# Expert results stored by slot with SyncE and gathered back by token, in both expert stages

**Trace summary.** How to read it: one execution, slowest core, us unless ns; L and a number is a source line. 1 busy time by engine, 2 the same in 40 slices (tenths; PEclk the granted TensorE clock), 3 DMA queues, 4 the chain that set the end, 5 groups by cost and what they waited for, 6 DMA issues and landing times.

```text
span 343.4 us, 7398 instructions
## 1 busy us (share of the span) xinstructions
PE 249.8 (73%) x2338; PEld 185.4 (54%) x2339; DVE 214.0 (62%) x613; ACT 139.0 (40%) x329; POOL 185.7 (54%) x293
## 2 busy tenths in 40 slices
PE   0741599998806937896999999999771189988850
PEld 0740599887703614443555555554660189977740
DVE  3649266555539976763888888756637736555424
ACT  1552144333203940153676767677420034433310
POOL 1402757777714211174786877786510567777750
PEclk9999999999975985558999999999865569999995
DMA  7980111112140477673121220000310011112218
GB/s 227 406 284 0 46 40 57 47 53 54 48 137 3 143 212 231 206 237 126 51 71 43 81 97 3 6 3 3 93 31 0 13 43 55 55 48 53 53 39 244
DMA packets 32529, 31.28 MB, mean 91 GB/s; under 512 B 3121, under 2 KB 28082, under 8 KB 32498
## 3 DMA queue, kind: packets, MB, share of 16 engines
q1 hardware_dynamic: 29494, 24.82, 22.2%
q0 software_dynamic: 2944, 6.04, 6.3%
q10 hardware_dynamic: 60, 0.02, 0.0%
HBM read 18.22 MB, written 12.45 MB: 89 GB/s over the span
## 4 chain that ended last, share of the span: by engine, by line
PE 38%; DVE 22%; DMA 13%; POOL 13%; issue 8%; ACT 2%; SPq 2%; ACTq 0%; POOLq 0%; DVEq 0%
PE bank L1037 6%; POOL arena L425 6%; POOL y_d L431 5%; PE bank L1048 5%; DVE mh L897 5%; DMA y_d<-ys_sb,tok_s 5%; PE bank L1187 4%; PE bank L1123 4%; DMA arena<-xn_d,tok_g 4%; PE bank L1129 3%; PE bank L1209 3%; PE bank L1004 3%; DMA ks<-sp_d 2%; DVE arena L779 2%; PE bank L1145 2%
## 5 line engine op out<-in xcount | busy, mean ns | idle before, releaser
L626 ACT ACTIVATE arena<-bank 128x512 f32<-128x512 f32 x96 | 55.7, 599 | 33.1 <-PE bank L1145 33.0
L425 POOL DMA_INDIRECT arena<-xn_d,tok_g x46 | 45.2, 983 | 20.3 <-issue 12.5
L431 POOL DMA_INDIRECT y_d<-ys_sb,tok_s x46 | 45.8, 995 | 17.9 <-issue 10.7
L1037 PE MATMUL bank<-xsT,arena 128*128 128x128 f32 x368 | 53.5, 292 | 0.9 <-DVE arena L816 0.7
L1048 PE MATMUL bank<-experts,arena 128*128 x368 | 51.7, 284 | 0.1
L1037 PEld LDWEIGHTS bank<-xsT,arena 128*128 128x128 f32 x368 | 48.0, 204 | 3.4 <-ACT xsT L540 0.9
L897 DVE TENSOR_REDUCE mh<-bank 128x2 f32<-128x512 f32 x64 | 42.3, 686 | 11.1 <-PE bank L1129 11.0
L1048 PEld LDWEIGHTS bank<-experts,arena 128*128 128x128 f32 x368 | 45.6, 194 | 1.8 <-issue 0.5
L492 POOL TENSOR_SCALAR_AFFINE_SELECT arena<-arena 128x512 f32<-128x512 f32 x64 | 40.4, 638 | 9.6 <-ACT arena L626 9.0
L1123 PE MATMUL bank<-cb 64*128 64x128 bf16 (+1 forms) x192 | 33.4, 266 | 15.0 <-DMA ks<-sp_d 7.2
L546 ACT ACTIVATE arena<-bank,arena 128x128 f32<-128x128 f32 x92 | 28.8, 364 | 37.3 <-PE bank L1037 37.3
(11 more groups left out here) (116 smaller groups left out, 359.6 us busy)
## 6 DMA issues: line engine op xcount, KB each, us to landing
sp_d<-spl SPq DMA_DIRECT2D x32, 192.0 KB, 3.8
experts<-in_experts SPq DMA_DIRECT2D x8, 578.0 KB, 9.0
qz<-sp_d SPq DMA_DIRECT2D x16, 192.0 KB
ks<-sp_d SPq DMA_DIRECT2D x16, 192.0 KB
xn_d<-xn SPq DMA_DIRECT2D x8, 256.0 KB, 4.5
arena<-y_d SPq DMA_DIRECT2D x8, 256.0 KB, 3.3
x<-in_x SPq DMA_DIRECT2D x4, 256.0 KB, 4.8
out<-x SPq DMA_DIRECT2D x4, 256.0 KB, 2.4
```

The source lines that it names most:

```text
L425: pool.indirect_dma_start(xs_sb[:, t % RING, :], None, xn_d[:, :], bass.IndirectOffsetOnAxis(ap=tok_g[:, t:t + 1], axis=0)).then_inc(e_xs[ ...
L431: pool.indirect_dma_start(y_d[:, :], bass.IndirectOffsetOnAxis(ap=tok_s[:, t:t + 1], axis=0), ys_sb[:, t % OUT, :], None).then_inc(e_st[f] ...
L626: act.activation(pT[:, g % 2, u, :], bank[2 + u % 2][:, :], ACT.Exp, scale=SCALE).then_inc(a_e, 1)
L1037: mm = pe.matmul(bank[2 + 2 * (k % 2) + c // 2][:, (c % 2) * P:(c % 2 + 1) * P], ew[:, k % WRING, c * P:(c + 1) * P], xsT[:, k % 2, :], st ...
```

**Timings so far.**

- time, median of 3 runs: 344.37 us (342.87 to 345.03)
- the profiled execution: time, span in the profile: 345.76 us, 343.4 us
- busy share PE, DVE, ACT, POOL: 73%, 62%, 40%, 54%
- 46 gathers on POOL (L425): 45.2 us busy, mean 983 ns
- 46 scatters on POOL (L431): 45.8 us busy, mean 995 ns
- stage one: first and last result on DVE (L823) start at: 44.52 us, 94.21 us
- stage two: first and last result on DVE (L823) start at: 281.17 us, 330.70 us
- end: 16 scaled adds (L848): 336.32 us, 4.29 us long
- granted TensorE clock, 54 to 82 us and 290 to 321 us: 1.00, 1.00

**Task.**

```python
# x: 8 x 256 x 128 float32; 8 experts, hidden size 512; 16 heads of 8
def ffn(x):                                  # top-1 mixture of experts
    probs = softmax(x @ w_gate + b_gate)
    route_p, route_idx = max(probs), argmax(probs)
    h = relu(einsum('nd,edm->enm', x, W1) + b1)
    y = einsum('enm,emd->end', h, W2) + b2
    return y[route_idx, arange(n)] * route_p
x = x + 0.5 * ffn(layernorm(x))
x = x + attn(layernorm(x))                   # causal attention, RMS norm inside
x = x + 0.5 * ffn(layernorm(x))
```

**Change tried.** The scatter in the expert loop is gone. SyncE stores every sorted result tile to `ysort_d` in slot order. After a stage, GpSimd waits for all 23 stores and gathers each of the 16 token tiles back by the slot number (`sloti`) of its tokens. In stage one these gathers stand between the layernorm pieces (`ln_scale`) of GpSimd's queue, and the combine of the last block moves behind the first block's `quad_rest` and `quad_v` in VectorE's queue. In stage two all sixteen stand at the end.

```diff
@@ tensors
-        sloti = sb("sloti", [P, NT], I32)
-        tilei = sb("tilei", [P, NT], I32)
+        sloti = sb("sloti", [P, NT], U32)
+        tilei = sb("tilei", [P, NT], U32)
-        y_d = nc.dram_tensor("y_d", [NOTOK + NS * P, D], F32, kind="Internal").ap()
+        ysort_d = nc.dram_tensor("ysort_d", [NS * P, D], F32, kind="Internal").ap()
@@ SyncE
-            def y_loads(f):
-                for k in range(OUT):
-                    sp.wait_ge(e_st[f][k], 16 * ((NS - k + OUT - 1) // OUT))
-                for q in range(NQ):
-                    sp.dma_start(yg[:, 4 * q:4 * q + 4, :], tok_view(y_d, q)).then_inc(y_ld[f][q], 16)
+            def sorted_stores(f):
+
+                for t in range(NS):
+                    sp.wait_ge(e_yc[f], t + 1)
+                    sp.dma_start(ysort_d[t * P:(t + 1) * P, :], ys_sb[:, t % OUT, :]).then_inc(e_st[f][t % OUT], 16)
...
-            y_loads(0)
+            sorted_stores(0)
...
-            y_loads(1)
+            sorted_stores(1)
@@ GpSimd
-                def scatter(t):
-                    pool.wait_ge(e_yc[f], t + 1)
-                    pool.indirect_dma_start(y_d[:, :], bass.IndirectOffsetOnAxis(ap=tok_s[:, t:t + 1], axis=0),
-                                            ys_sb[:, t % OUT, :], None).then_inc(e_st[f][t % OUT], 16)
-
...
-                pool.wait_ge(r_tok[f], 2)
+                pool.wait_ge(r_tok[f], 1)
                for t in range(AHEAD):
                    gather(t)
                for t in range(NS):
                    if t + AHEAD < NS:
                        gather(t + AHEAD)
-                    scatter(t)
...
-            for q in range(NQ):
-                ln_scale(1, q)
+            def y_gathers(f, q, first=0, last=4):
+
+                for t in range(4 * q + first, 4 * q + last):
+                    pool.indirect_dma_start(yg[:, t, :], None, ysort_d[:, :],
+                                            bass.IndirectOffsetOnAxis(ap=sloti[:, t:t + 1], axis=0)
+                                            ).then_inc(y_quad[1][q] if f else y_row[t] if q == 0 else y_quad[0][q - 1], 16)
+
+            def all_stored(f):
+                for k in range(OUT):
+                    pool.wait_ge(e_st[f][k], 16 * ((NS - k + OUT - 1) // OUT))
+            all_stored(0)
+            y_gathers(0, 0)
+            y_gathers(0, 1)
+            ln_scale(1, 0)
+            y_gathers(0, 2)
+            ln_scale(1, 1)
+            y_gathers(0, 3, 0, 2)
+            ln_scale(1, 2)
+            y_gathers(0, 3, 2, 4)
+            ln_scale(1, 3)
...
             expert_tiles(1)
+            all_stored(1)
+            for q in range(NQ):
+                y_gathers(1, q)
@@ VectorE
-                dve.tensor_copy(tok_s[:, :], tokf[:, :]).then_inc(r_tok[f], 1)
...
             def combine(f, q):
-                dve.wait_ge(y_ld[f][q], 16)
+                if f == 1:
+                    dve.wait_ge(y_quad[1][q], 64)
+                elif q > 0:
+                    dve.wait_ge(y_quad[0][q - 1], 64)
                 for t in range(4 * q, 4 * q + 4):
+                    if f == 0 and q == 0:
+                        dve.wait_ge(y_row[t], 16)
                     i1 = dve.scalar_tensor_tensor(x[:, t, :], yg[:, t, :], pr[:, t:t + 1], x[:, t, :],
                                                   ALU.mult, ALU.add)
...
-            for q in range(NQ):
+            for q in range(3):
                 combine(0, q)
                 ln_stats(1, q)
                 if q > 0:
                     ln_apply(1, q - 1)
             quad_rest(0)
+            quad_v(0)
+            combine(0, 3)
+            ln_stats(1, 3)
+            quad_split3(0)
+            ln_apply(1, 2)
+            quad_rest(1)
+            quad_v(1)
             ln_apply(1, 3)
-            quad_v(0)
-            quad_split3(0)
-            for q in range(1, NQ):
+            quad_split3(1)
+            for q in range(2, NQ):
                 quad_rest(q)
                 quad_v(q)
                 quad_split3(q)
```

More of the change, by code:

```diff
@@ L252, in build @@
         e_st = [sems(f"out_scattered{f}_", OUT) for f in range(2)]
-        y_ld = [sems(f"y_loaded{f}_", NQ) for f in range(2)]
+        y_row = sems("y_tile_gathered", 4)
+        y_quad = [sems(f"y_quad_gathered{f}_", NQ - 1 + f) for f in range(2)]
         comb = sems("combined", 2)
```

**Effect.** Change in run time: +3.5%.

The changed kernel takes 359.2 us (median of 10 runs, 354.95 to 361.83) against 345.69 us before (10 runs of the same calls, 342.87 to 348.95). These medians stand 13.5 us apart. Some executions fall in a slower state of the chip, so every ratio here is taken from the fast executions alone, while the medians are over all of them. The ratio is 1.035, with a 95% interval of 1.030 to 1.040: slower by about 12 us. The profiled executions span 355.2 and 343.4 us, 11.8 us apart.

The account below looks back on a forecast made before the run. It took GpSimd to bound each expert stage before, and TensorE once the 23 scatters went. 344.4 + 9 (stage two) + 3 (attention start) = 356 us, 80% range 349 to 361; slower by over 1% given 92%.

Parts of the forecast that it names:

- the one term that was too small: Start of attention, after stage one's gathers: 3 us of delay, with the 8 us saved in stage one spent before it.
- TensorE as the new limit of the loops: Expert loops of both stages: without scatters TensorE limits at 1.89 us per tile, last results 8 us earlier.
- The 2.5 us a tile: Expert loops before the change: GpSimd's gather of 0.95 us, 0.30 us before it, and a scatter of the same length.
- The tail of stage two: Kernel end: last store 2.2 us after its result, sixteen gathers at 1.25, landing about 3, adds 1.1, output 2.8 us.
- The net of stage two: Stage two with its tail: output at 352.2 against 343.4 us, 9 us slower despite the last result coming 8 us earlier.
- The gathers in stage one: Behind stage one: gathers from 88.5 to about 113 us, last rows near 115, first split store from 114.95 to about 118.
- The way to the other side: Stage one's saved 8 us reach attention nearly whole: 345 us, or 343 with faster gathers; faster by over 1% given 3%.
- a sum of 12 us: Whole kernel: 9 us slower from stage two plus 3 us of delay at attention, added to 344.4 us.

**Why the prediction was right, and the one term that was too small.**

The forecast was 356 us, 349 to 361, slower; 359.2 us was measured, a ratio of 1.035 (1.030 to 1.040) to before. The main cause of the slowdown is the end of the kernel: sixteen indirect gathers, issued by GpSimd one every 1.25 us behind the last expert store of stage two, with only VectorE's scaled adds beside them. With the change in stage two alone, the kernel took 354.56 us against 344.4; with those sixteen gathers replaced by four plain loads (rows left in slot order) the whole changed kernel took 341.22 us.

- **TensorE as the new limit of the loops: right.** The forecast had 1.89 us per tile once the scatters leave GpSimd, and last results 8 us earlier. In the change 22 tiles took 42.1 us, 1.92 each, against 49.5; the last result of stage one started 7.1 us earlier, and stage two's loop was 7.4 us shorter. The 2.5 us a tile that it gave GpSimd before are too many: a tile took 2.25 us (49.5 by 22), with six of the 23 token gathers done ahead of the loop; the sum did not use that figure.
- **The tail of stage two: right.** The forecast let the last store land 2.2 us after its result, then sixteen gathers at 1.25 us, about 3 us to land, 1.1 us of adds and 2.8 us of output, together 29.4 us. Measured were 28.9 us, of which the gathers' starts alone span 18.7 (328.86 to 347.58). Two small terms cancel: the last gather's rows were there 1.5 us after its issue ended and not 3, and 4.0 us passed after the last add and not 2.8. With eight of the sixteen gathers replaced by two plain loads the tail was 19.6 us, 1.2 us less for each one left out. The net of stage two was forecast at +9 and came to +8.8 in the traces and +10.2 when timed alone (354.56 us against 344.4). The Trainium skill, DMA: Bandwidth & Descriptors, section "Anatomy of one DMA — SWDGE (gpsimd) path", puts a fixed cost of about 2.0 us on each DMA, most of it completion. By that rule a gather is there some 2.15 us after its issue (an estimate from the page's fit for 64 KB); the trace has 2.44 from its start for the last one. That time is paid once here: each gather starts 1.25 us after the one before, while that one is still in flight for 2.44, and what repeats is the 1.25 us on GpSimd.
- **The gathers in stage one: the instants came out near the forecast, the term in the sum was too small.** The adds of the last block were forecast near 115 us, the first split store near 118, the delay of attention at 3 us. Measured: 115.25, 118.56, and 3.5 us (the first exponential at 149.1 against 145.6). But with stage two put back, so that the change stood in stage one alone, the kernel took 350.75 us against 344.4: 6.35 us, and the term was 3. What it left out goes with TensorE's clock behind a stage whose bursts and pauses have moved. In the kernel before, the granted clock was back at full rate from 165 us; in the change from 171; in the run of stage one alone it was 0.80 between 174 and 177. In all three TensorE had stood idle once for 2.7 to 3.3 us early in attention, and ran at half rate (1.2 of 2.4 GHz) for about 4, 6 and 13 us behind that pause. In the run of stage one alone attention began 1.5 us late and its exponentials then took 99.6 us instead of 95.7, 1.5 and 3.9 us, less 0.4 us gained behind them: the 5.0 us of its trace. The step that was mis-sized is the sentence "I take 3 us of delay at the start of attention": the delay there was right (counted from the first result of stage one, attention began 3.0 us late in the change and 2.3 in that run), and up to 4 us more came in the length of attention, with half rate behind the pause. Why the half rate lasts 4 us once and 13 another time, with TensorE busy in both, is open; that the half rate costs the time is read from the traces, and no run sets it apart. The Trainium skill, TensorE: Matmul & The Clock Gate, section "Part 1: The HAM clock gate", says that the default state is throttled and that activity releases the throttle; by that rule the price of a pause goes on after the pause ends, and the traces agree: in the run of stage one alone the granted clock was 0.50 from 162 to 174 us, with TensorE busy for 11.86 of the 12 us, behind a pause of 2.65.
- **The way to the other side did not happen, but its premise is possible.** The forecast named as its rival that the saved 8 us of stage one reach attention whole. They do when four plain loads (rows left in slot order) replace the gathers of stage one: the first exponential comes at 136.1 us, 9.5 earlier than before, and the kernel takes 343.39 us even with the slow tail. With the gathers in place, the rows of block 2 and 3 are there too late: their adds start at 107.33 and 115.25 us, against 105.06 and 108.0 before.

Medians put the change at 13.5 us, the ratio at about 12, the traces at 11.8, and the two stages timed alone add up to 16.5. These figures come from different calls, and the point at which the clock returns moves the attention part by several us, so the split is good to about 2 us: some 9 to 10 for stage two, 3 to 6 for stage one. The change's own profile is a mild one: its attention took 96.8 us from the first to the last exponential, against 99.2 to 99.6 in three other profiles with the same stage one. So it is in part luck that a sum of 12 us, with one of its terms at half of what it measured alone, came so near the total.

**What to carry to other kernels.**

When work leaves a loop because its engine is the bottleneck, ask where it comes back. A scatter per tile may run beside the products; the gather that replaces it needs every tile stored, so all of it stands behind the loop, at 1.25 us on GpSimd for each 64 KB here, and at the end of a kernel nothing hides it. Here 46 scatters of 1.28 us inside the loops were traded for 32 gathers of 1.25 us outside them: fewer, and dearer.

When a stage ahead of a TensorE-bound one is moved or reshaped, look at the granted clock of the first 30 us behind it as well as at the start of the stage, and for pauses of TensorE in it.

**What the runs showed of the hardware that was not expected.**

- The same attention code took 91.9 to 99.6 us from its first to its last exponential, depending on what went before it: 95.7 in the kernel before, 96.8 in the change, 91.9 with the third split of block 0 moved ahead of the adds of block 3 in VectorE's queue, 99.0 to 99.6 in the other four runs that changed stage one. The shortest goes with full clock by 159 us and no long pause of TensorE in attention, the longest with a pause of 2.65 us and full clock only after 174.
- A store of 64 KB by SyncE was there 1.50 us after issue at the end of stage two in the change; GpSimd's scatter of the same 64 KB took 2.23 us at the end of the kernel before. In the run with four plain loads in stage two the same store took 1.95 us.
- After the wait for the last store ended, 0.70 us passed before the first gather started on GpSimd, and 0.30 us before each later one.
